# The tile loops of PE, ACT and VectorE in three mixture-of-experts layers are written out as 23 steps in a row

## The diff under test

PE, ACT and VectorE run the 23 steps through a new helper that calls each step with constants, without a loop. SyncE and GpSimd, which issue the transfers, keep the loop. The steps, their order, the semaphores and the tiles are the same; the waits of the three engines are against constants. Because the search in layer 3 was tied to "inside the loop", its condition now names the same 18 steps by number.

```diff
--- before.py
+++ after.py
@@ -133,6 +133,11 @@
         for k in range(2, 2 + PERIOD):
             step(Step(q, k))
     for k in range(2 + PERIOD * ROUND_TRIPS, NT):
+        step(Step(0, k))
+
+
+def steps_in_a_row(step):
+    for k in range(NT):
         step(Step(0, k))
 
 
@@ -1398,7 +1403,7 @@
             s_search, s_kept = (signal("moe_cap_search_chain", 5 * SEARCH_STEPS), signal("moe_cap_kept_chain", 0)) if L == 3 else (None, None)
 
             def searching(s):
-                return L == 3 and not s.now
+                return L == 3 and (not s.now or 2 <= s.k < 2 + SEARCH_STEPS)
 
             def searched(s):
                 return L == 3 and s.now and s.k == 2 + SEARCH_STEPS
@@ -1614,7 +1619,7 @@
                         cap_search["count_by_limit"](t_eng)
                     output(s)
 
-                steps(t_eng, step)
+                steps_in_a_row(step)
 
             def h_cols(s, z, p):
                 if s.half:
@@ -1747,7 +1752,7 @@
                             for q2 in quarters2(s.at(1).half)[q]:
                                 high2(s.at(1), q2)
 
-                steps(a, step)
+                steps_in_a_row(step)
                 evict(Step(0, NT - 1))
 
             def vector(v):
@@ -1869,7 +1874,7 @@
                         cap_search["drop_over_cap"](v, after_search)
 
                 after_search = Chain(v, s_kept) if L == 3 else None
-                steps(v, step)
+                steps_in_a_row(step)
                 evict_with_bias(Step(0, NT - 1))
 
             return (Stage(sync, gpsimd, scalar, vector, tensor),
```

## What the kernel has to compute

```python
# layer 0
h = jax.nn.gelu(jnp.einsum('bnd,edf->benf', x, w1))
expert_out = jnp.einsum('benf,efd->bend', h, w2)
output = jnp.einsum('bne,bend->bnd', comb, expert_out)
...
# layer 2
hmid = jax.nn.relu(jnp.einsum('ecd,edf->ecf', xb, W1) + b1[:, None, :])
yb = jnp.einsum('ecf,efd->ecd', hmid, W2) + b2[:, None, :]
...
# layer 3; cap = int(1.25 * ((T * 2 + 8 - 1) // 8))
top_g, tok_idx = jax.lax.top_k(gates.T, cap)
xe = x[tok_idx]
h = jax.nn.silu(jnp.einsum('ech,ehi->eci', xe, gate_w)) * jnp.einsum('ech,ehi->eci', xe, up_w)
ye = jnp.einsum('eci,eih->ech', h, down_w) * top_g[..., None]
out = jnp.zeros_like(x).at[tok_idx.reshape(-1)].add(ye.reshape(-1, H))
```

## The kernel as it stood

| | us |
|---|---|
| median of 3 runs | 1932.37 (1927.97 to 1935.73) |
| profiled execution, its own time | 1935.65 |
| its span in the trace | 1933.8 |
| PE busy | 1554.2 (80%) |
| PEld (weight loads of PE) busy | 1445.4 (75%) |
| VectorE (DVE) busy | 1406.3 (73%) |
| ScalarE (ACT) busy | 917.7 (47%) |
| GpSimd (POOL) busy | 522.6 (27%) |
| DMA, share of 16 engines on the two data queues | 33.2% and 4.4% |
| chain that ended last, by engine | PE 62%, DVE 18%, ACT 6%, issue 6%, POOL 5%, DMA 3% |

### One profiled run, no edit

One profiled execution on the slowest core, in us unless ns is written; L12 is line 12 of the kernel. 1 busy time (PEld: TensorE's weight loads), 2 busy tenths in 40 slices (PEclk: granted clock), 3 DMA queues, 4 the chain that ended last, 5 costly groups with the idle time before them and its releaser, 6 DMA issues.

```text
span 1933.8 us, 32462 instructions
## 1 busy us (share of the span) xinstructions
PE 1554.2 (80%) x10556; PEld 1445.4 (75%) x10556; DVE 1406.3 (73%) x2854; ACT 917.7 (47%) x1792; POOL 522.6 (27%) x676
## 2 busy tenths in 40 slices
PE   3896399998588999967647999975983599898993
PEld 3786399998477888856546999974873599797993
DVE  4884788885788387774357888868875589697985
ACT  2453266674245433222305766742451476575761
POOL 2531144442153100000103344322430133232320
PEclk9997599999699799988657999986996799898997
DMA  2001577772200200000207778731000577575754
GB/s 77 1 23 44 172 227 242 244 243 86 87 1 12 71 23 1 1 1 1 66 1 234 248 226 256 238 119 44 12 12 22 184 241 243 174 235 193 239 189 150
DMA packets 176712, 236.07 MB, mean 122 GB/s; under 512 B 18424, under 2 KB 120972, under 8 KB 176588
## 3 DMA queue, kind: packets, MB, share of 16 engines
q1 hardware_dynamic: 165356, 203.74, 33.2%
q0 software_dynamic: 11232, 30.69, 4.4%
HBM read 210.66 MB, written 23.72 MB: 121 GB/s over the span
## 4 chain that ended last, share of the span: by engine, by line
PE 62%; DVE 18%; ACT 6%; issue 6%; POOL 5%; DMA 3%; SPq 0%; POOLq 0%; ACTq 0%; DVEq 0%
PE psum L1521 12%; PE psum L1523 12%; PE psum L1522 12%; PE psum L606 4%; PE psum L1974 3%; PE psum L1975 3%; PE psum L1976 3%; POOL probs L525 2%; PE psum L991 2%; PE psum L587 2%; DVE x L1903 2%; PE psum L2209 2%; DVE sums L796 2%; PE psum L572 1%; POOL kbd L533 1%
## 5 line engine op out<-in xcount | busy, mean ns | idle before, releaser
L1521 PE MATMUL psum<-xT_parts,w_parts 128*128 128x256 f32 x1024 | 301.9, 295 | 51.0 <-DVE xT_parts L1771 30.2
L1522 PE MATMUL psum<-xT_parts,w_parts 128*128 128x256 f32 x1024 | 298.1, 291 | 0.0
L1523 PE MATMUL psum<-xT_parts,w_parts 128*128 128x256 f32 x1024 | 297.8, 291 | 0.0
L1757 DVE TENSOR_TENSOR w_parts<-arena,w_parts 128x512 fp32r<-128x512 f32 x368 | 237.4, 687 | 60.6 <-ACT w_parts L1632 57.6
L1521 PE MATMUL psum<-w_parts,h_parts 128*128 128x256 f32 x936 | 272.6, 291 | 2.2 <-DVE w_parts L1765 2.2
L1522 PE MATMUL psum<-w_parts,h_parts 128*128 128x256 f32 x936 | 265.4, 284 | 0.0
L1523 PE MATMUL psum<-w_parts,h_parts 128*128 128x256 f32 x936 | 265.4, 284 | 0.0
L1632 ACT CAST w_parts<-arena 128x512 fp32r<-128x512 f32 x368 | 209.7, 624 | 105.6 <-DMA arena<-in_L_ffn_gate_w 37.9
L1521 PEld LDWEIGHTS psum<-xT_parts,w_parts 128*128 128x128 f32 x1024 | 205.3, 200 | 57.5 <-issue 39.7
L1522 PEld LDWEIGHTS psum<-xT_parts,w_parts 128*128 128x128 f32 x1024 | 205.5, 201 | 0.0
L1523 PEld LDWEIGHTS psum<-xT_parts,w_parts 128*128 128x128 f32 x1024 | 205.0, 200 | 0.0
(11 more groups left out here) (349 smaller groups left out, 3499.9 us busy)
## 6 DMA issues: line engine op xcount, KB each, us to landing
arena<-in_L_ffn_w SPq DMA_DIRECT2D x92, 512.0 KB, 4.8
arena<-in_L_ffn_W SPq DMA_DIRECT2D x92, 512.0 KB, 5.8
arena<-in_L_ffn_gate_w SPq DMA_DIRECT2D x46, 512.0 KB, 5.3
arena<-in_L_ffn_up_w SPq DMA_DIRECT2D x46, 512.0 KB, 6.3
arena<-in_L_ffn_down_w SPq DMA_DIRECT2D x46, 512.0 KB, 4.5
y_back<-ys_scratch SPq DMA_DIRECT2D x48, 256.0 KB, 3.8
xn_scratch<-xn SPq DMA_DIRECT2D x12, 512.0 KB, 3.5
arena<-in_L_ffn_b SPq DMA_DIRECT2D x23, 128.0 KB, 4.3
```

Source lines behind the costliest of these rows:

```text
L1521: t_eng.matmul(o, ah, bh, start=first, stop=False)
L1522: t_eng.matmul(o, ah, bl, start=False, stop=False)
L1523: return t_eng.matmul(o, al, bh, start=False, stop=last)
L1757: ins = v.tensor_tensor(lo, raw_in[m][s.u][:, quarter(q)], hi.bitcast(FP32), ALU.subtract)
```

## Expected

PE was taken to set the pace in the swiglu layer, busy 89.4 of 90 us in the loop's last trip. Terms 22 + 3.4 + 1 = 26 us off 1932 gave 1906 us, 8 in 10 between 1894 and 1920 us.

## Measured

New time over old: 0.9847, so faster.

| | before | after |
|---|---|---|
| median of 3 runs, us | 1932.37 (1927.97 to 1935.73) | 1906.36 (1903.88 to 1906.97) |
| ratio, 95% interval | | 0.9847 (0.9823 to 0.9871) |
| span in the trace, us | 1933.8 | 1902.1 |
| mean granted TensorE clock | 0.888 | 0.897 |
| "issue" in the chain that ended last | 6% | 4% |

What follows compares the result with a forecast made beforehand.

Steps and rivals of the forecast that it cites:

- The 22 us for the two backward branches of PE's loop in the swiglu layer: Swiglu layer: PE's "issue" pauses, 9.24 and 8.73 us, plus 2 us each at half clock, go when written out.
- The term for the clock: Swiglu layer: after each pause about 4 us at clock 0.50 do 2 us of work, costing 2 us more.
- Why a branch costs 9 us: Swiglu layer: two "issue" pauses, 9.24 and 8.73 us, one trip apart, taken as PE's two backward branches.
- the way to the slower side: Pause is code fetching, paid in straight code too: nine pauses of 9 to 11 us, 1995 us; chance of slower 0.04.
- The relu layer's 3.4 us: Relu layer: half tiles' transposes 34.22 then 32.49 us apart, read as a smaller branch cost, 1.7 us per trip, twice.
- The 1 us for constants in place of register values: Waits against constants shorten some of the chain's 0.3 us "issue" pieces; 1 us, as straight code has similar pieces.
- The entry of nothing for the gelu layer: Gelu layer: the distance between half tiles' transposes is even, so no gain was entered.
- What was to eat some of it: Swiglu layer: VectorE comes near its limit and weight loads get less time, giving back some 5 to 10 us.

## Review

### Why the prediction was right in time and wrong in two of its readings

**The forecast.** 1906 us with a range of 1894 to 1920 was forecast, 1906.36 us was measured (ratio 0.9847, 0.9823 to 0.9871). The close hit is partly luck. The terms as measured come to 28.8 us (23.3 for the two pauses with their half clock, 5.5 for lighter code) where 26 were forecast. 3.4 us were entered for a cost that isn't there, and 4.5 were missing from the smallest term. With the 2.9 us of a clock that fell in the one trace of before (below) they make the 31.7 us by which the two profiled spans differ, while the medians differ by 26.0. Three runs a side don't settle such differences: runs of the kernel before, on one chip, spread from 1928.97 to 1940.98 us.

**The main cause.** Before the change PE stood still for 9.24 and 8.73 us at the two backward branches of its loop in the swiglu layer, and did its next products at half clock, which cost 2.75 and 2.56 us more. Writing out PE's steps takes these 23.3 us away. PE stood still because its code was fetched again: its instruction queue brought nine packets of 16 KB after each of the two branches, three of them within each pause. Moved along by 230 instructions, the same loops ran without these packets and without the pauses. With only PE's steps written out the kernel took 0.9875 (0.984 to 0.9911) of the time of before; with PE's loop kept and the other two engines' steps written out it kept pauses of 8.55 and 8.13 us and took 0.9986 (0.9967 to 1.0005).

**The 22 us for the two backward branches of PE's loop in the swiglu layer** held: 24.4 us were measured there between the first and the seventh half tile (the tiles of 128 pairs, seven in a layer, three steps apart). The term for the clock, 2 us a pause, was 2.6 to 2.75 us: it was worked out from two windows of 2 us at 0.50, and the next one was still at 0.56. The other 1.1 us is PE's lighter program: where nothing else happens, three steps take 45.4 us in place of 45.6.

**Why a branch costs 9 us** was read too simply, as a price of the branch. It is a price of where the loop lies in PE's code. With all loops kept and the code ahead of them 230 PE instructions longer, both pauses were gone and the kernel took 0.9891 (0.9858 to 0.9925); with 256 instructions they were back (8.25 and 8.80 us; 1.0013, 0.9996 to 1.0029). The instruction queue shows what goes on. The kernel that was moved by 230 instructions fetched 59 packets of 16 KB in all, and none between 1643 and 1841 us, while its swiglu loop ran on. Its compiled program has 15,200 PE instructions of 64 bytes, 59.4 packets, so it was read once and no loop was fetched a second time. The two kernels with pauses fetched 76 and 77 packets, 18 of them behind the two branches, nine for each. The fully written-out kernel, 21,805 instructions or 85.2 packets, fetched 85 and didn't pause for them. So the mechanism that was named as the way to the slower side, bringing in PE's code, is the one behind the pause, but only at a branch and only in some places. The Trainium skill, "Runtime: NRT & Kernel Launch", section "Instruction fetch mechanics", says that instructions are refilled in blocks of 16 KB, or 256 instructions, by a queue of the engine's own, and that "A taken branch whose target isn't in the current 2-page window forces a DMA fetch of the target page before execution can continue". The block size agrees with the 256 that brought the pauses back and with the packets' size; the fetch on a branch agrees with the three packets within each pause. A window of two pages doesn't fit PE here, and the measurement decides: a body of 1,544 instructions, six blocks' worth, was repeated without a fetch.

**The relu layer's 3.4 us** were put down to a smaller cost of the same branch, because two of its half tiles lay 34.22 and the next 32.49 us apart. That step was wrong. In the kernel with all loops kept and moved by 230 instructions the distances were 32.9, 32.5, 32.8, 32.5, 32.7 and 32.5 us. The difference of 0.3 us that is left in turn isn't of PE's branch either, as it stays when PE's steps alone are written out (32.5 and 32.2). The longer distances of before are two falls of PE's clock to 0.50 behind waits of 2.07 and 1.88 us for VectorE: 8 or 9 products in 1.5 us in place of 15, 2.9 us in both falls together. Those falls aren't certain to come: behind the same 2.07 us wait the moved kernel stayed at 1.00.

**The 1 us for constants in place of register values** was too small. Measured against the moved kernel, which has all loops and no clock fall, the written-out kernel is 187.6 against 189.1 us in the gelu layer, 193.0 against 195.9 in the relu layer, and 272.6 against 273.7 in the swiglu layer: 5.5 us in all. This is all that written-out steps save beside the pauses; how much of it is the waits, and how much the addresses that came from the register or the branches themselves, no run shows. PE's own program gives the gelu and swiglu parts (187.6 and 272.3 us with PE alone written out, 189.2 us in the gelu layer with PE's loop kept); in the relu layer either side alone gives about 1.5 us (194.4 us in both kernels). The entry of nothing for the gelu layer missed 1.6 us of this.

**What was to eat some of it**, VectorE near its limit and weight loads with less time, didn't show. VectorE is busy 42.4 of 45.4 us and in the layer's middle, from 1557 to 1830 us, PE waited for it once, 0.30 us. The DMA moves 237 to 240 GB/s, as it did before in the stretches without a pause.

**The way to the slower side** was that straight code pays the same 9 us once per six tiles. It didn't happen once: the chain after has no such piece in the swiglu layer, although nine packets more were fetched than before. Straight code is fetched while PE works: 14 of the packets start between 1603 and 1830 us, where PE never stood still for 0.3 us.

**Open** is the rule that says which places pause. The swiglu loop paused where it was and moved by 256 instructions, and didn't when moved by 230 or 460; that fits blocks of 256, but two places that pause don't prove a period. In the compiled programs the loop touches seven blocks of 256 both before and moved by 230, if the program begins on a block; what stands ahead of it at launch wasn't in them, and how far ahead the queue fetches wasn't measured. Whether shorter bodies can pause at some place is open as well: those of 1,057 to 1,517 instructions in the other two layers didn't where they lay. Why the pause lasts 8 to 9 us, with three packets of 0.9 to 1.9 us in it, is open too.

### What to carry to other kernels

A pause marked "issue" at a loop's backward branch is worth a look at the packets of the engine's instruction queue: if they come to more than the program's length, code is being fetched again. Writing the loop out cured it here, and so did moving the loop by 230 instructions; this kernel, with a loop body of 1,544 PE instructions, gained or lost 24 us through an edit far ahead of the loop. So when an unrelated edit changes the time, compare the pauses at the branches before believing in the edit.

### What was not expected of the hardware

- 26 PE instructions more or less in straight code, 1.3 ms ahead of the loop, switch two pauses of 8 to 9 us and 18 packets of 16 KB on or off.
- A loop body of 1,544 PE instructions could be repeated with no fetch at all (no packet of PE's instruction queue in 198 us), so the same body is held in one place and not in another.
- PE's clock fell to half behind a wait of 1.88 us in one execution and stayed at full behind one of 2.07 us in another kernel, in the relu layer both times.
